# Key mean squares as two rounded matmuls, round tails, attention beginnings and the last mixture by groups

## The diff under test

- Mean squares: DVE splits each chunk of squares into a rounded part and the rest; two rounded matmuls take the place of one 32-bit matmul.
- Rounds: the search for the largest keys of a round's last batch moves into the next round, behind its routing; the rounds' last scalings and picks are reordered.
- Layer 0 attention: the turned probabilities are copied out in four pieces, each with its own count; queries are read in place; the loop of TensorE is written out.
- Attentions with heads: the sixteen small loads of the output weights move from the layernorm's scope to the attention's; the first keys' low parts and the first block of queries are made behind the flag's computation.
- Last mixture: experts run group by group; all weights stay in memory; the first group's up-projections stand inside the routing; gates, turned by TensorE and spread by one rounded matmul, are multiplied into the hidden values by DVE, so the down-projection has the weights stationary, adds all experts in PSUM and moves 400 columns; outputs are turned back, added and stored by group.

```diff
             def scores(b, h, j):
                 pe.wait_ge(ctxT_in[j], 16 * h + 16)
-                pe.wait_ge(q1_ready, b + 1)
-                pe.wait_ge(kept, b + 1)
+                pe.wait_ge(kept, 4 * b + 4)
                 for at, n in KCHUNKS:
-                    last = pe.matmul(ps[0:SQ, j, at:at + n], q1[:, j, :], ctxT[:, j, at:at + n],
+                    last = pe.matmul(ps[0:SQ, j, at:at + n], qT[:, b, :], ctxT[:, j, at:at + n],
                                      start=True, stop=True)
                 last.then_inc(scored, 1)
 
...
                 for t in range(KT):
                     last = pe.transpose(ps[0:rows(t), j, t * 128:t * 128 + SQ],
                                         probs[:, j, t * 128:t * 128 + rows(t)], k.ident[0:SQ, 0:SQ])
-                last.then_inc(turned, 1)
-                pe.wait_ge(kept, b + 3)
+                    if t % 4 == 3:
+                        last.then_inc(turned, 1)
                 pe.wait_ge(ctx_in[j], 32 * h + 32)
                 pe.wait_ge(added, b + 1)
                 for t in range(KT):
+                    if t in (0, 4, 8, KT - 1):
+                        pe.wait_ge(kept, 4 * b + (9, 10, 11, 12)[(0, 4, 8, KT - 1).index(t)])
                     last = pe.matmul(py[0:SQ, j, 0:D], probsT[0:rows(t), j, t, :], ctxN[0:rows(t), j, t, :],
                                      start=(t == 0), stop=(t == KT - 1))
                 last.then_inc(outed, 1)
 
+            pe.wait_ge(q_kept, TG)
             scores(0, 0, 0)
-            with pe.Fori(0, (B - 2) // 2) as i:
+            for i in range((B - 2) // 2):
                 scores(2 * i + 1, i, 1)
...
             def turns(b, j):
-                act.wait_ge(turned, b + 3)
                 act.wait_ge(outed, b + 1)
-                act.copy(probsT[:, j, 0:KT - 1, :],
-                         ps[:, j, 0:128 * (KT - 1)].rearrange("p (t q) -> p t q", q=128)[:, :, 0:SQ]).then_inc(step, 1)
+                for r in range(3):
+                    act.wait_ge(turned, 3 * b + 7 + r)
+                    n = 4 if r < 2 else 3
+                    act.copy(probsT[:, j, 4 * r:4 * r + n, :],
+                             ps[:, j, 512 * r:512 * r + 128 * n].rearrange("p (t q) -> p t q", q=128)[:, :, 0:SQ]).then_inc(kept, 1)
                 act.copy(probsT[0:KLAST, j, KT - 1, :],
-                         ps[0:KLAST, j, 128 * (KT - 1):128 * (KT - 1) + SQ]).then_inc(step, 1)
-                act.wait_ge(step, 2 * b + 2)
-                act.sem_inc(kept, 1)
-
-            act.sem_inc(turned, 2)
+                         ps[0:KLAST, j, 128 * (KT - 1):128 * (KT - 1) + SQ]).then_inc(kept, 1)
+
+            act.sem_inc(turned, 6)
             act.sem_inc(outed, 2)
...
-                dve.tensor_copy(q1[:, j, :], qT[:, b, :]).then_inc(q1_ready, 1)
...
-            pe.wait_ge(self.squared, 3 * b + ci + 1)
-            pe.matmul(bank[:, 0:m], self.k.blockavg[:, :], self.ksq[:, a:a + m], start=True, stop=True).then_inc(self.n_full, 1)
+            pe.wait_ge(self.averaged, 1)
+            pe.wait_ge(self.low_ready, 3 * b + ci + 1)
+            pe.matmul(bank[:, 0:m], self.average[:, :], self.khigh[:, ci % 2, 0:m], start=True, stop=False)
+            pe.matmul(bank[:, 0:m], self.average[:, :], self.klow[:, ci % 2, 0:m], start=False, stop=True).then_inc(self.n_full, 1)
...
+    def normals_dve(self, dve, b, banks):
+
+        for ci in range(3):
+            a, m = KCHUNKS[ci]
+            n = 3 * b + ci + 1
+            dve.wait_ge(self.squared, n)
+            if n > 1:
+                dve.wait_ge(self.n_full, n - 1 if ci == 0 else max(n - 2, 1))
+            dve.tensor_copy(self.khigh[:, ci % 2, 0:m], self.ksq[:, a:a + m]).then_inc(self.high_ready, 1)
+            dve.wait_ge(self.high_ready, n)
+            dve.tensor_tensor(self.klow[:, ci % 2, 0:m], self.ksq[:, a:a + m], self.khigh[:, ci % 2, 0:m].bitcast(F32),
+                              ALU.subtract).then_inc(self.low_ready, 1)
+        for ci in range(3):
...
+    def largest_dve(self, dve, b, layer):
+
+        dve.wait_ge(self.k_kept, 6 * b + 3 * layer)
+        dve.tensor_reduce(self.store.peak[:, layer - 1, b:b + 1], self.made[:, self.place(b, layer), :], X, ALU.max,
+                          apply_absolute_value=True).then_inc(self.peaked, 1)
...
-            for h in range(H):
-                g, p, j = h // GH, h % GH // 2, h % 2
-                at = 32 * g + (HD + 1) * j
-                pool.dma_start(wo2[at:at + HD, p, :], ins[f"wo{layer}"][h * HD:(h + 1) * HD, :]).then_inc(wo_in, 16)
...
+        @block.gpsimd
+        def _(pool):
+            for h in range(H):
+                g, p, j = h // GH, h % GH // 2, h % 2
+                at = 32 * g + (HD + 1) * j
+                pool.dma_start(wo2[at:at + HD, p, :], ins[f"wo{layer}"][h * HD:(h + 1) * HD, :]).then_inc(wo_in, 16)
...
-                block_queries(0)
-                if masked:
-                    mask_values(0)
...
+            for half in range(2):
+                low_keys(0, half)
+                if half == 0:
+                    block_queries(0)
+            if masked:
+                mask_values(0)
             dve.wait_ge(numer_free, 1)
             dve.wait_ge(flag_ready, 1)
             dve.sem_inc(parted, 1)
...
+            if layer == 0:
+                dve.tensor_copy(maker.average[:, :], k.blockavg[:, :]).then_inc(maker.averaged, 1)
...
+            if layer:
+                for n in (1, 2):
+                    maker.largest_dve(dve, mine[0] - 1, n)
             for b in early:
-                maker.keys_dve(dve, b, banks)
+                maker.normals_dve(dve, b, banks)
+                for n in (1, 2):
+                    maker.largest_dve(dve, b, n)
...
-            maker.keys_dve(dve, late[0], banks)
...
+            maker.normals_dve(dve, late[0], banks)
             scale(0)
-            maker.keys_dve(dve, late[1], banks, (lambda: scale(1), lambda: scale(2)))
+            for n in (1, 2):
+                maker.largest_dve(dve, late[0], n)
+            maker.normals_dve(dve, late[1], banks)
+            scale(1)
+            scale(2)
             if more:
                 pick(0)
-                pick(1)
-            scale(3)
-            if more:
-                pick(2)
-                pick(3)
+                scale(3)
+                for g in range(1, TG):
+                    pick(g)
+            else:
+                scale(3)
+                for n in (1, 2):
+                    maker.largest_dve(dve, late[1], n)
...
-            def down(e, j, g, prev=0):
-                s = TG * e + g - prev
-                pe.wait_ge(h_ready, FC * s + 2 * FC)
-                pe.wait_ge(y_added, s + 1)
-                gg = (g - prev) % TG
-                for jb in range(BG):
-                    for ci in range(FC):
-                        last = pe.matmul(py[0:SQ, gg % 2, jb * D:(jb + 1) * D], hidden[:, gg % 2, ci, jb * SQ:(jb + 1) * SQ],
-                                         w2[:, j, ci, :], start=(ci == 0), stop=(ci == FC - 1))
-                last.then_inc(y_full, 1)
-
...
-                    dve.wait_ge(y_full, s + 3)
-                    for jb in range(BG):
-                        b = g * BG + jb
-                        dve.scalar_tensor_tensor(acc[:, b, :], py[0:SQ, g % 2, jb * D:(jb + 1) * D], own[:, j, b:b + 1],
-                                                 acc[:, b, :], ALU.mult, ALU.add).then_inc(step, 1)
-                    dve.wait_ge(step, s * BG + BG)
-                    dve.sem_inc(y_added, 1)
...
+            for e in range(E3):
+                sp.dma_start(w1[:, e, :], ins["L3_W1"][e]).then_inc(w_in[e], 16)
+                sp.dma_start(b1[:, e, :], ins["L3_b1"][e]).then_inc(w_in[e], 16)
+                sp.dma_start(w2[:, e, :, :], ins["L3_W2"][e].rearrange("(c p) d -> p c d", p=128)).then_inc(w_in[e], 16)
...
+            for g in range(TG):
+                s = slice(g * BG, (g + 1) * BG)
+                sp.wait_ge(added, g + 1)
+                sp.dma_start(out[s].rearrange("b q d -> q b d"), k.x[:, s, :]).then_inc(stored, 16)
+            sp.wait_ge(stored, 16 * TG)
...
+            def pick(n):
+                g, e = divmod(n, E3)
+                if n == 0:
+                    pe.wait_ge(own_ready, TG)
+                    pe.wait_ge(picker_made, 1)
+                if n >= 2:
+                    pe.wait_ge(scaled, n - 1)
+                pe.matmul(pw[:, n % 2, 0:NTG], picker[:, e, :], own[:, g * NTG:(g + 1) * NTG],
+                          start=True, stop=True).then_inc(w_full, 1)
+
+            def down(n):
+                g, e = divmod(n, E3)
+                if e == 0 and g >= 2:
+                    pe.wait_ge(y_kept, g - 1)
+                pe.wait_ge(scaled, n + 1)
+                for ci in range(FC):
+                    pe.matmul(py[:, g % 2, 0:NTG], w2[:, e, ci, :], hidden[:, g % 2, e, ci, :],
+                              start=(e == 0 and ci == 0), stop=False)
+
...
```

(230 more changed lines are left out.)

172 lines of the change are left out of this document (removed).

## What the kernel has to compute

```python
# layer 0 attention (one head)
q = jnp.einsum('bsd,od->bso', query, W) + b
attn_weights = jax.nn.softmax(jnp.einsum('bqd,bkd->bqk', q, memories) + add_mask, axis=-1)
attn_outputs = jnp.einsum('bqk,bkd->bqd', attn_weights, memories)
...
# layer 3 attention: 16 heads of 8, keys normalised per head
rms = jnp.sqrt(jnp.mean(xf * xf, axis=-1, keepdims=True) + EPS)
k = rms_norm(kv[:, :, 0], gk).transpose(0, 2, 1, 3)
...
# layer 3 mixture: 8 experts, the two best for each token, a capacity C for each expert
h = jax.nn.gelu(jnp.einsum('ecd,edf->ecf', xe, W1) + b1[:, None, :], approximate=False)
ye = jnp.einsum('ecf,efd->ecd', h, W2) + b2[:, None, :]
out = ye[idx1, pos1] * (w1 * keep1)[:, None] + ye[idx2, pos2] * (w2 * keep2)[:, None]
```

## Baseline

| what | value |
|---|---|
| time, median of 3 runs | 2509.19 us (2508.78 to 2511.66) |
| the profiled execution | 2497.96 us, span 2496.2 us |
| TensorE matmul busy | 2116.4 us, 85% of the span |
| VectorE busy | 1296.2 us, 52% |
| ScalarE busy | 1457.8 us, 58% |
| GpSimd busy | 239.8 us, 10% |
| mean granted TensorE clock | 0.916 of full speed |

### Profiler output for the unedited kernel

One profiled execution on the slowest core, in us unless ns is written; L12 is line 12 of the kernel. 1 busy time (PEld: TensorE's weight loads), 2 busy tenths in 40 slices (PEclk: granted clock), 3 DMA queues, 4 the chain that ended last, 5 costly groups with the idle time before them and its releaser, 6 DMA issues. The chain is left out here.

```text
span 2496.2 us, 44542 instructions
## 1 busy us (share of the span) xinstructions
PE 2116.4 (85%) x17610; PEld 1451.4 (58%) x17610; DVE 1296.2 (52%) x1701; ACT 1457.8 (58%) x1766; POOL 239.8 (10%) x307
## 2 busy tenths in 40 slices
PE   4766988979889469999846999988956999976998
PEld 2543755847658246666534666655644666655886
DVE  4553443334333466666467777754456666643111
ACT  2334446445554558888735888875435888862333
POOL 1005023141330400000010000010010000000000
PEclk9996999979989779999968999998978999986999
DMA  5758446355463548788235777831036778710000
GB/s 173 226 178 282 169 157 227 113 190 196 159 232 112 169 111 186 187 186 187 66 83 123 186 186 186 186 79 35 0 81 145 185 187 186 186 47 1 26 17 22
DMA packets 119703, 352.73 MB, mean 141 GB/s; under 512 B 20122, under 2 KB 54800, under 8 KB 118896
## 3 DMA queue, kind: packets, MB, share of 16 engines
q1 hardware_dynamic: 105568, 321.35, 47.4%
q0 software_dynamic: 13936, 28.59, 4.0%
HBM read 257.58 MB, written 91.23 MB: 140 GB/s over the span
## 5 line engine op out<-in xcount | busy, mean ns | idle before, releaser
L947 ACT ACTIVATE a_probs<-a_score 128x1200 f32<-128x1200 f32 x768 | 858.0, 1169 | 203.4 <-PE a_score L860 203.4
L860 PE MATMUL a_score<-a_qstack,a_kstack 128*128 128x400 f32 x2304 | 552.2, 372 | 56.9 <-DVE a_qstack L1030 56.0
L860 PEld LDWEIGHTS a_score<-a_qstack,a_kstack 128*128 128x128 f32 x2304 | 379.9, 190 | 226.9 <-issue 177.1
L822 PE MATMUL a_numer<-a_probs,a_v 128*18 128x200 f32 (+1 forms) x9216 | 470.9, 335 | 0.0
L822 PEld LDWEIGHTS a_numer<-a_probs,a_v 128*18 128x18 f32 (+1 forms) x9216 | 228.2, 97 | 184.2 <-issue 88.1
L1021 DVE TENSOR_TENSOR a_kstack<-a_kraw,a_kstack 64x2888 fp32r<-64x2888 f32 x90 | 284.8, 3164 | 2.8
L1030 DVE TENSOR_TENSOR a_qstack<-a_qrep,k_groupmask 128x1600 fp32r<-128x1600 f32 x48 | 87.6, 1825 | 173.5 <-PE a_score L860 144.4
L1016 DVE CAST a_kstack<-a_kraw 128x2888 fp32r<-128x2888 f32 x90 | 149.8, 1665 | 10.7 <-DVE a_own L1081 9.3
L1572 ACT ACTIVATE f3d_hidden<-f3d_ph,f_b 128x400 f32<-128x400 f32 x128 | 76.1, 594 | 116.5 <-PE f3d_ph L1530 109.2
L1782 PEld LDWEIGHTS f0r_ph<-f0r_xsT,f0r_w 128*128 128x128 f32 x896 | 119.3, 198 | 30.0 <-issue 12.0
L1782 PE MATMUL f0r_ph<-f0r_xsT,f0r_w 128*128 128x128 f32 x896 | 123.1, 282 | 8.9 <-DVE f0r_xsT L1963 8.9
(11 more groups left out here) (370 smaller groups left out, 2754.2 us busy)
## 6 DMA issues: line engine op xcount, KB each, us to landing
a_kraw<-keys SPq DMA_DIRECT2D x384, 361.0 KB, 7.2
values<-kv_vst SPq DMA_DIRECT2D x32, 1296.0 KB, 5.5
a_v<-values SPq DMA_DIRECT2D x48, 864.0 KB, 5.8
keys<-kv_made SPq DMA_DIRECT2D x48, 722.0 KB, 5.3
l0a_ctxT<-in_ctxT SPq DMA_DIRECT2D x16, 722.0 KB, 6.4
kv_ctxT<-in_ctxT SPq DMA_DIRECT2D x16, 722.0 KB, 8.2
l0a_ctx<-in_ctx SPq DMA_DIRECT2D x16, 704.0 KB
l0a_mask<-in_mask_BxSxS_ik SPq DMA_DIRECT2D x16, 564.1 KB
```

The costliest lines, as they stand in the source:

```text
L822: last = pe.matmul(numer[32 * g:32 * g + PC, p * 2 * SQ:(p + 1) * 2 * SQ], v[0:rows(t), j, t, (2 * g + p) * PC:(2 * g + p + 1) * PC], prob ...
L860: last = pe.matmul(to, kstack[:, j, g * SK + t * 128:g * SK + (t + 1) * 128], qstack[:, j, g * GH:(g + 1) * GH, :], start=True, stop=not s ...
L947: act.activation(probs[:, n % NP, :].rearrange("p (g q) -> p g q", g=SPAN), slot_ps[:, n % 2, :, 0:GQ], ACT.Exp, scale=HSCALE).then_inc(ex ...
```

## Timing with the edit

Faster: a run takes 3.6% less time than it did.

The changed kernel takes 2417.9 us (median of 4 runs, 2412.11 to 2427.1) against 2508.99 us (4 runs, 2506.59 to 2511.66): a ratio of 0.964, 95% interval 0.9608 to 0.9672, or 91 us less. The profiled execution shows 2415.3 us against 2496.2 us.

What follows compares the result with a forecast made beforehand. TensorE was taken as busy for 85% of the span, but each stage was priced alone where it stands still or repeats work; savings of 27, 33, 10 and 8 us sum to 78 us, giving 2431 us, between 2406 and 2460.

Steps and rivals of the forecast that it cites:

- the flag's overlap: Attention beginnings, three layers: overlapping the flag with the first low keys saves some 2 us more in each.
- the mixture: Last mixture: a new down-projection shape and a quarter of the up-projections moved into the routing save net 33 us.
- the loads: Attention beginnings, three layers: without GpSimd's sixteen loads in the layernorm's scope, about 3 us of barrier stays, about 7 us saved.
- the rounds' tails: Rounds: two 1.65 us searches for the largest leave the tail of three rounds, 10 us at most; 8 us counted.
- The cheaper down-projection: Last mixture: about 93 us instead of 116.8 us, 23 us less; gate matmuls cost 11 us, turns back 2 us.
- The up-projections inside the routing: Last mixture: a quarter of the up-projections, 23 us, moves into the routing, where TensorE idles.
- Layer 0 attention: Output matmuls wait 23.3 us for ScalarE's copies; copying in pieces leaves about half of that, saving 10 us.
- The split of the mean squares: Rounds: 48 rounded matmul pairs save 11 us, but DVE's order holds the added steps behind searches; nothing counted.
- The way to a slower kernel: Rounds: two added DVE steps stall TensorE and ScalarE 2 us for each of 48 chunks, 96 us; 2523 us; slower: chance 0.03.

## Afterwards

### Why the sum of the prediction held while its parts were off

Forecast were 2431 us (2406 to 2460) and a faster kernel; measured were 2417.9 us and 91 us less. The main cause of the gain is time in which TensorE stood still around stage beginnings: the new last mixture alone took 39.8 us off (2468.09 against 2507.92 us), mostly because its experts start 33.7 us sooner after the layernorm (10.5 instead of 44.2 us by the traces), and the two changes to the attentions' beginnings, each tried alone on the kernel before, took 27.6 us (2481.75 against 2509.3 us) and 13.3 us (2495.98 us). With the rounds alone (2.9 us less) that is 83.6 us; the 7.5 us left to the measured 91 us are near what layer 0's attention gives by the traces, 9 to 21 us, which was not run alone.

That the forecast total of 78 us came within 13 us of the measured 91 is in part luck. Two terms were 28.4 us too low together (the flag's overlap and the mixture), and two were 12.8 us too high (the loads and the rounds' tails), which took up part of it.

- **Loads moved out of the layernorm's scope: 7 us a layer foretold, 4.4 us measured.** The mechanism was right, and the scope did end 9.4 us earlier (from its first fill or load to ScalarE's next work, 844.73 to 867.51 us before and 842.98 to 856.34 us after). What was not priced is what comes next: ScalarE copies both halves of the first keys before anything else, and the second half had not landed, 4.66 us of new wait in the changed kernel and 4.17 us with the loads moved alone.
- **Overlap at the flag: 2 us a layer foretold, 9.2 us measured.** This is the largest miss. The 2 us had no working behind them, and the step did not look at what VectorE does behind the flag. In the kernel before, it had no work there, and 9.52 us passed until it did the first instruction behind the branch, with TensorE idle. The change puts 8.2 us of needed work there. The page of each kernel says it in one row (busy us, mean ns, idle time before and what ended it), before and then after: TensorE's wait ahead of the scores, over the three layers, falls from 56.0 to 28.9 us.

```profile
L860 PE MATMUL a_score<-a_qstack,a_kstack 128*128 128x400 f32 x2304 | 552.2, 372 | 56.9 <-DVE a_qstack L1030 56.0
```

```profile
L872 PE MATMUL a_score<-a_qstack,a_kstack 128*128 128x400 f32 x2304 | 551.9, 371 | 30.0 <-DVE a_kstack L1029 28.9
```

- **Last mixture: 33 us foretold, 39.8 us measured, by another split.** The cheaper down-projection was to bring 10 us net of gate matmuls and turns. Its busy time fell by 22.8 us as foretold, but the gate matmuls took 14.1 us, not 11, and from the first up-projection to the end of the program the time went from 209.5 to 204.4 us. (With all up-projections behind the routing, where none of them waits for it, that stretch took 201.2 us, so the cheaper loop is worth 8.3 us.) The up-projections inside the routing were to bring 23 us, a quarter of their work. The run with them put behind the routing lost 16.4 us. What the prediction left out is that the routing itself became shorter, by 18.3 us: the bias is no longer a pass of its own (32 matmuls over 7.1 us and a 2.3 us add), a chain of 32 additions to count tokens became one scan, and one barrier between scopes is gone.
- **Layer 0 attention: 10 us foretold, 10.9 us by the two traces, 9 to 21 us by all.** The size came out near by luck, as the working missed. TensorE's wait for ScalarE's copies of the turned probabilities did not halve, it vanished (23.3 to 0.4 us). With it VectorE's waits for TensorE fell by 48.9 us, and 39 us more of VectorE's waiting for the mask's load took most of that back.
- **Tails of the rounds: 8 us foretold, 2.9 us measured.** The failed step counted the three tails that get shorter and not the fourth, which gets 4.5 us longer.
- **The split of the mean squares: nothing foretold, nothing measured.** Putting one 32-bit matmul back in the changed kernel gave 2414.9 us, inside the scatter of 2412 to 2427 us. The 11 us that 48 shorter matmuls were said to save, and that the sum left out, are not in the records either: the 48 rounded pairs were busy for 49.9 us, the 48 32-bit matmuls before for 46.6 us.
- **The way to a slower kernel** (a split that stalls TensorE and ScalarE by 2 us a chunk) did not come: without the split the time is the same. Its terms, 78 us saved and 96 us lost, make 2527 us and not the 2523 us stated.

The two profiles alone mislead in one place. They show the rounds 9.1 us slower. But the profiled execution of before was 11 us under its own median (2497.96 against 2508.99 us), and three other kernels with the same old rounds show 640.2 to 645.7 us from the first slots to layer 1's fill, where that execution had 630.4 and the changed kernel 640.0 us. A quick execution was the yardstick, so the 9.1 us are not a cost of the change, and the two profiles differ by 81 us where the medians differ by 91.

### What to carry to other kernels

Price a branch that depends on computed data by the first instruction behind it, not by the few instructions that make the flag; work that does not depend on it belongs between the flag and the branch, so that the engine is busy meanwhile. Look at which engine's small jobs hold the end of a scope, and move those that nothing in it needs; then ask whether the next stage's data will be there any earlier. In a last stage that TensorE bounds, an early start and a short routing were worth more (33.7 us of earlier start) than a cheaper shape of the main matmul (8.3 us).

### What the runs showed of the hardware that was not expected

The stall at the branch ends soon after instructions have been loaded. In the 10 us behind the flag of the kernel before, the DMA engines were busy with the next batch's keys, and among them was one load of instructions on each of two queues (the DMA view of 892 to 902 us: queue, packets, MB, share):

```profile
DMA  9989997999999996998999999998989998999899
...
q8 instruction: 1, 0.02, 0.8%
q14 instruction: 1, 0.01, 0.3%
```

In the changed kernel, from 879 to 888 us, the engines stand nearly idle for the first half, and the loads of keys come behind:

```profile
DMA  0000000003000000009818899999999999989598
...
q8 instruction: 2, 0.03, 1.9%
q14 instruction: 2, 0.02, 0.9%
```

The Trainium skill, page "Runtime: NRT & Kernel Launch", section "Instruction fetch mechanics", says that instructions are fetched in blocks of 16 KiB by the sequencer's own DMA queue and that a taken branch whose target is not in the two blocks at hand stalls until the target is fetched. The trace agrees with the blocks on queue 8 (2.31 MB in 141 packets, 16.4 KB each; on queue 14 they are half as large, 0.48 MB in 58 packets) and with a stall at the branch, 9.52 us here.

The other traces show the same at every flag. In the four kernels with the old order, three layers each, the load on queue 8 begins 7.2 to 7.6 us after the flag and ends 0.6 to 1.2 us before VectorE starts again, with the DMA engines full of key loads all that time. In the four kernels with the new order the next keys are issued only when the first low keys are made; the DMA engines are idle at the flag, the load begins 2.0 to 2.5 us after it and has ended by 3.4 us, while VectorE still works on its 8.2 us. So the new order also brings the code 5 us sooner. That the key loads delay it is what these 24 flags agree with; no run moved the key loads alone, and the traces do not say for which engine a load of instructions is.

ScalarE also stops for 1.4 to 3.5 us at a time in the rounds, most often at a batch of keys, in code that was not changed, and the trace names no engine for it. This is the kernel before with the flag's part alone:

```profile
563.87 0.61 ACT L563 ACTIVATE kv_ksq<-f0r_py,kv_cols 128x420 f32<-128x420 f32 x1 [1.75 <-remote]
...
566.66 0.69 ACT L570 ACTIVATE kv_made<-f0r_py,kv_cols 128x512 f32<-128x512 f32 x1 [2.19 <-remote]
```

All other profiled executions have such stops, and the profiled execution of before has none of over 1 us: from its first squares to its first Silu it took 24.7 us in each of rounds 2 to 4, the others 25.1 to 29.9 us. What they wait for stays open.
